# Moving the normalise-and-rescale step of each output tile three schedule steps earlier in an attention kernel

## The chip, the cores and the metric

The kernel runs on one core of one Trainium2 chip. The metric is the device time of one execution in microseconds (us), the median of several runs. Engines are named as in the profile: PE is TensorE's matmul stream and PEld its weight loads, DVE is VectorE, ACT is ScalarE, POOL is GpSimd, SP is SyncE, which here only issues DMAs.

## The reference

The input x is (2, 2048, 1024) in float32. One attention layer with 32 heads of 32 elements, a single shared key and value head and a causal mask is followed by a residual and a layer normalisation; a 1024 x 1024 product (written as an FP8-style scaled product with clipping) with a second residual and layer normalisation follows.

```python
q = (x @ wq_w.T + wq_b).reshape(b, t, H, HD)
k = (x @ wk_w.T + wk_b); v = (x @ wv_w.T + wv_b)      # one head each
scores = jnp.einsum('bqhd,bkd->bhqk', q, k1) / jnp.sqrt(HD)
scores = jnp.where(causal, scores, -jnp.inf)
attn = jnp.einsum('bhqk,bkd->bqhd', softmax(scores), v1)
x = layernorm(x + attn.reshape(b, t, H * HD) @ wo_w.T + wo_b)
x_scale = 448 / max|x|;  w_scale = 448 / max|weight|
out = clip(x * x_scale) @ clip(weight * w_scale) / (x_scale * w_scale)
x = layernorm(x + out)
```

## The kernel before

The kernel has three stages: the projections (to about 450 us of the profile), attention with the output projection and the first layer normalisation (450 to 2165 us), and the second product with its normalisation (the rest). The change lies in the middle stage.

**Tiles and steps.** The 4096 rows are 32 query tiles of 128 rows. They are taken in 16 pairs; a pair is one tile near the end of the sequence and one near its start, so that every pair has 17 key tiles in all. A query tile has two groups of 16 heads. One *step* is one group of heads of one query tile against one tile of 128 keys, so a pair has PAIR = 34 steps and the stage has STEPS = 544. Every engine has the same written-out loop `for s in range(STEPS + SLOTS_OVER)`, and executes in it strictly in order:

- PE in iteration s: `scores(s + 1)` (L1146: 4 matmuls into PSUM banks 0 to 3, in two halves), `weigh_values(s - 1)` (L1158: 8 matmul instructions in the trace), at the end of a group `denominators` and `spread_out` (L1168, L1176), and then the *fillers*: pieces of the output projection of an earlier tile (`half_projection`, L1128 and L1131, 25 matmuls for half a tile, spread over six iterations, so about four in each).
- ACT in iteration s: the two halves of `exp` of step s (L697), the copies at the end of a group (L707), `att_hi` of a tile (L712), and the *scale row* of a tile (L716): `res = res * 1/deviation + shift`, 128 x 1024.
- DVE in iteration s: adding the probabilities of step s to `acc` (L926, L930: 128 x 2048, both inputs in SBUF), the two `add_residual` calls of a tile (L909), its statistics (L751, L753), and at the place LARGEST the maximum of its absolute values (L951).
- POOL: the causal mask of a group's first step (L568), `att_lo` of a tile (L573), and for each tile three operations on one column, 128 x 1: add epsilon (L519), power -0.5 (L521), shift (L526), each with a wait on the one before.
- SP: the loads of queries and of the residual `res` (L464), and one step after the scale row the store of `res` to DRAM (L468).

The score banks exist once. `scores(s + 1)` writes its first half only when the first half of `exp(s)` is read out, and the second half likewise:

```python
for p in range(2):
    pe.wait_ge(p_done, 2 * s + p + 1)      # in scores(s): exp(s - 1), half p
```

**Where a tile's work is placed.** `places(q)` gives for tile q the nine steps SPLIT, HALF0, HALF0_END, SUM0, HALF1, HALF1_END, SUM1, SCALE_ROW, LARGEST, counted from the beginning of the next pair. For the first tile of a pair the fillers take steps 7 to 12 and 15 to 20, for the second 24 to 29 and 32 to 37; steps 3 to 6, 13 and 14, 21 to 23 and 30 to 31 of a pair have none. SUM1 (21 and 38) is where DVE adds the second half and makes the statistics and POOL the three small operations. The ACT loop then has

```python
if s in scale_at:
    q = scale_at[s]
    act.wait_ge(ln1, q * LN + LN - 2)      # all three POOL operations of tile q
    nc.scalar.activation(res[:, q % 2], ... scale=moments[:, q % 2, 2:3]).then_inc(ln1, 1)
```

after the two `exp` halves of that step, and the next `exp` is queued behind it. `ln1` counts eight updates per tile (LN = 8): two statistics, the aggregate, three from POOL, the scale row and the maximum.

Of the kernel before, what the change touches and what calls it, by code (L numbers as in the profile page):

```python
# [44 lines left out]
def build(nc, x_t, x, w_qkv, b_qkv, w_o, b_o, w_f, out, B, T, H):  # L45
# [39 lines left out]
    with ctx:  # L85
# [194 lines left out]
        def places(q):  # L280


            p, second = divmod(q, 2)
            if p < len(pairs) - 2:
                names = (21, 24, 29, 30, 32, 37, 38, 43, 45) if second else (4, 7, 12, 13, 15, 20, 21, 26, 28)
                base = (p + 1) * PAIR
            elif p == len(pairs) - 2:
                names = (17, 20, 23, 24, 26, 29, 30, 35, 36) if second else (4, 7, 10, 11, 13, 16, 17, 22, 23)
                base = (p + 1) * PAIR
            else:  # L290
                names = (39, 40, 40, 41, 40, 40, 41, 42, 43) if second else (30, 33, 34, 35, 36, 37, 38, 39, 40)
                base = p * PAIR
            return [base + at for at in names]

        def at_place(name):

            return {places(q)[name]: q for q in range(TILES)}
# [5 lines left out]
        for q in range(TILES):  # L303
            at = places(q)
            for half, first, last in ((0, at[HALF0], at[HALF0_END]), (1, at[HALF1], at[HALF1_END])):
                for place in range(first, last + 1):
                    fillers.setdefault(place, []).append((q, half, place - first, last - first + 1))
# [955 lines left out]
```

## Time and profile before

| | us |
|---|---|
| median of 3 runs | 2567.51 |
| lowest and highest run | 2567.14, 2568.59 |
| the profiled execution, its own time | 2568.59 |
| its span from first to last instruction | 2566.8 |
| PE busy | 2472.8 (96% of the span) |
| DVE, ACT, POOL busy | 1730.6, 1298.5, 791.7 |

The span is 1.8 us shorter than the time of the same execution; the difference lies ahead of the first and behind the last instruction. The times in a timeline are us from the span's start. PEclk is the TensorE clock that was granted, as a share of 2.4 GHz: 1.00 is 2.4 GHz and 0.50 is 1.2 GHz.

### The profile page before, as it was taken

What the parts mean: (1) busy time and instruction counts of PE and PEld (TensorE: products, weight loads), DVE (VectorE), ACT (ScalarE), POOL (GpSimd) and SP (SyncE); (2) the same over time, 40 slices, a digit from 0 to 9 for tenths busy, and PEclk for the clock granted to TensorE, in tenths of its full rate; (3) what the DMA queues carried; (4) which work ended last, traced back from release to release, by engine and by line L of the source; (5) the groups of instructions that cost most, each with busy time, mean ns of one, the idle gap of its engine ahead of it and who ended that gap; (6) DMA issues with size and microseconds to landing.
All of it is one profiled execution on the core that took longest, in us unless ns stands there. A gap on an engine that the chain in (4) does not pass through costs nothing.

```text
span 2566.8 us, 36172 instructions
## 1 busy us (share of the span) xinstructions
PE 2472.8 (96%) x14312; PEld 1525.6 (59%) x14312; DVE 1730.6 (67%) x1293; ACT 1298.5 (51%) x1412; POOL 791.7 (31%) x442
## 2 busy tenths in 40 slices
PE   7999998899999999999999999999999993999998
PEld 5888886345555555555555455555555552888887
DVE  6333336898777787878788778787787763444444
ACT  1222223776667666766676766766676652000000
POOL 2242221122213222332232222222232222565663
PEclk9999999899999999999999999999999996999999
DMA  7334333432311221122222221222121203222221
GB/s 234 135 122 150 136 131 119 109 100 57 69 42 42 63 62 43 42 63 53 53 42 51 64 54 43 50 55 63 42 62 43 51 29 119 74 90 86 94 82 66
DMA packets 150742, 198.01 MB, mean 77 GB/s; under 512 B 8558, under 2 KB 108878, under 8 KB 148558
## 3 DMA queue, kind: packets, MB, share of 16 engines
q1 hardware_dynamic: 126990, 144.71, 21.7%
q10 hardware_dynamic: 23616, 51.39, 5.2%
q8 instruction: 97, 1.59, 0.3%
q14 instruction: 39, 0.32, 0.0%
HBM read 123.72 MB, written 72.35 MB: 76 GB/s over the span
## 4 chain that ended last, share of the span: by engine, by line
PE 92%; DVE 3%; DMA 1%; issue 1%; ACT 1%; POOL 1%; SPq 0%; ACTq 0%; POOLq 0%; DVEq 0%
PE bank L1146 20%; PE bank L1158 20%; PE bank L1131 16%; PE bank L1043 15%; PE bank L1208 14%; PE bank L1176 3%; PE bank L1168 2%; DVE acc L930 1%; PE bank L1197 1%; PE bank L1128 1%; ACT prob L697 1%; PE bank L1029 1%; DMA xt_raw<-x_t 1%; DMA w_stage<-w_qkv 0%; DMA x<-x_d 0%
## 5 line engine op out<-in xcount | busy, mean ns | idle before, releaser
L697 ACT ACTIVATE prob<-bank 128x1024 f32<-128x1024 f32 x1088 | 1054.9, 1022 | 480.7 <-PE bank L1146 478.4
L930 DVE TENSOR_TENSOR acc<-acc,prob 128x2048 f32<-128x2048 f32 x420 | 967.4, 2303 | 103.9 <-ACT prob L697 85.2
L1146 PE MATMUL bank<-q_st,keys 98*128 98x512 f32 x2176 | 636.3, 408 | 14.3 <-issue 10.0
L1158 PE MATMUL bank<-prob,v_t 128*32 128x512 f32 x4352 | 581.1, 606 | 4.2 <-issue 4.2
L1146 PEld LDWEIGHTS bank<-q_st,keys 98*128 98x128 f32 x2176 | 387.0, 189 | 248.8 <-ACT prob L697 160.1
L568 POOL TENSOR_SCALAR_AFFINE_SELECT prob<-prob 128x1024 f32<-128x1024 f32 x128 | 186.8, 1483 | 708.7 <-ACT prob L697 708.7
L1043 PE MATMUL bank<-xt_hi,w_hi 128*128 128x512 f32 x576 | 228.2, 396 | 16.2 <-DVE xt_lo L772 15.5
L926 DVE TENSOR_TENSOR acc<-prob 128x2048 f32<-128x2048 f32 x60 | 137.5, 2291 | 144.6 <-ACT prob L697 124.4
L1043 PE MATMUL bank<-xt_hi,w_lo 128*128 128x512 f32 x576 | 227.4, 395 | 0.0
L1043 PE MATMUL bank<-xt_lo,w_hi 128*128 128x512 f32 x576 | 227.2, 394 | 0.0
L573 POOL TENSOR_TENSOR att_lo<-att,att_hi 128x1024 fp32r<-128x1024 f32 x32 | 88.0, 2749 | 444.0 <-ACT att_hi L712 444.0
L1131 PE MATMUL bank<-wo_hi,att_lo 128*128 128x512 f32 x512 | 214.3, 419 | 0.0
L1131 PE MATMUL bank<-wo_lo,att_hi 128*128 128x512 f32 x512 | 214.1, 418 | 0.0
L1131 PE MATMUL bank<-wo_hi,att_hi 128*128 128x512 f32 x512 | 209.7, 410 | 0.0
L727 ACT ACTIVATE xs_hi<-bank 128x1024 fp32r<-128x1024 f32 x32 | 32.9, 1028 | 347.0 <-DVE y L758 328.6
L1158 PEld LDWEIGHTS bank<-prob,v_t 128*32 128x32 f32 x4352 | 85.9, 108 | 200.5 <-issue 196.7
L1208 PE MATMUL bank<-wf_hi,xs_hi 128*128 128x512 f32 x512 | 202.8, 396 | 0.0
L1208 PE MATMUL bank<-wf_lo,xs_hi 128*128 128x512 f32 x512 | 200.1, 391 | 0.0
L1208 PE MATMUL bank<-wf_hi,xs_lo 128*128 128x512 f32 x512 | 199.8, 390 | 0.0
L642 ACT ACTIVATE raw<-bank,bias 128x512 f32<-128x512 f32 x64 | 44.1, 688 | 291.2 <-PE bank L1043 278.8
L791 DVE CAST part_hi<-raw 128x512 fp32r<-128x512 f32 x64 | 41.7, 651 | 191.7 <-ACT raw L642 177.8
L1131 PEld LDWEIGHTS bank<-wo_lo,att_hi 128*128 128x128 f32 x512 | 96.7, 189 | 95.1 <-issue 82.5
(109 smaller groups left out, 2557.1 us busy)
## 6 DMA issues: line engine op xcount, KB each, us to landing
q_st<-q_hi_d SPq DMA_DIRECT2D x128, 256.0 KB
xt_raw<-x_t SPq DMA_DIRECT2D x16, 1024.0 KB, 6.6
q_hi_d<-part_hi ACTq DMA_DIRECT2D x64, 256.0 KB, 2.1
q_lo_d<-part_lo ACTq DMA_DIRECT2D x64, 256.0 KB, 2.3
q_st<-q_lo_d SPq DMA_DIRECT2D x64, 256.0 KB
res<-x SPq DMA_DIRECT2D x32, 512.0 KB, 6.0
x_d<-res SPq DMA_DIRECT2D x32, 512.0 KB, 2.7
x<-x_d SPq DMA_DIRECT2D x32, 512.0 KB, 3.2
```

What stands on the lines that cost most here:

```text
L568: nc.gpsimd.affine_select(out=tri, in_=tri, compare_op=ALU.is_ge, fill=0.0, base=0, pattern=[[0, 2 * HG], [1, P]], channel_multiplier=-1). ...
L573: nc.gpsimd.tensor_tensor(att_lo[:], att[:, q % TILES_KEPT], att_hi[:].bitcast(F32), ALU.subtract).then_inc(att_cut, 1)
L697: nc.scalar.activation(prob[:, s % SLOTS, 2 * p:2 * p + 2], bank[:, 2 * p:2 * p + 2], ACT.Exp, scale=SCALE).then_inc(p_done, 1)
L926: nc.vector.tensor_tensor(acc[:, n % 2], prob[:, (s - 1) % SLOTS], new, ALU.add).then_inc(acc_done, 2)
L930: nc.vector.tensor_tensor(acc[:, n % 2], acc[:, n % 2], new, ALU.add).then_inc(acc_done, 1)
L1043: last = nc.tensor.matmul(dst, (w_hi, w_lo)[a][:, m, k], (xt_hi[:, r], xt_lo[r])[c][:, k], start=(k == 0 and a == c == 0), stop=(k == KT - ...
L1131: last = nc.tensor.matmul(dst, (att_hi, att_lo)[a][:, k], (wo_hi, wo_lo)[c][:, k, cols], start=False, stop=(at == len(todo) - 1), skip_gro ...
L1146: last = nc.tensor.matmul(bank[:, g].rearrange("p (a n) -> p a n", n=P), keys[:, k // QT, k % QT * P:(k % QT + 1) * P], queries[:, :, g], ...
L1158: last = nc.tensor.matmul(bank[g * HD:(g + 1) * HD, 4 + n % 2], v_t[:, k // QT, k % QT], prob[:, s % SLOTS, g], start=(t == 0), stop=(t == ...
L1168: last = nc.tensor.matmul(bank[c * HD:(c + 1) * HD, DEN_BANK, 0:P], head_col[:, g], acc[:, n % 2, g, c * P:(c + 1) * P], start=(g == 0), s ...
L1176: last = nc.tensor.matmul(bank[:, DEN_BANK, c * P:(c + 1) * P], spread[:, c], r_den[:], start=True, stop=True)
L1208: last = nc.tensor.matmul(bank[:, 4 + 2 * (r % 2) + h], (xs_hi, xs_lo)[a][:, r % 2, k], (wf_hi, wf_lo)[c][:, k, cols], start=(k == 0 and a ...
```

## The change

For all tiles but the last pair's two, the places SCALE_ROW and LARGEST come three steps earlier. For the tiles of the first 14 pairs the scale row goes from 26 to 23 and from 43 to 40 (that is 9 to 6 of the pair after), the maximum from 28 to 25 and from 45 to 42. For the pair before the last, whose tiles are spread over shorter distances, 22 becomes 19 and 35 becomes 32. SUM1 stays, so the scale row follows SUM1 by two steps where it followed it by five. With SCALE_ROW moves the store of `res` on SP, which is issued one step after it. No instruction is added or removed.

```diff
             if p < len(pairs) - 2:
-                names = (21, 24, 29, 30, 32, 37, 38, 43, 45) if second else (4, 7, 12, 13, 15, 20, 21, 26, 28)
+                names = (21, 24, 29, 30, 32, 37, 38, 40, 42) if second else (4, 7, 12, 13, 15, 20, 21, 23, 25)
                 base = (p + 1) * PAIR
             elif p == len(pairs) - 2:
-                names = (17, 20, 23, 24, 26, 29, 30, 35, 36) if second else (4, 7, 10, 11, 13, 16, 17, 22, 23)
+                names = (17, 20, 23, 24, 26, 29, 30, 32, 33) if second else (4, 7, 10, 11, 13, 16, 17, 19, 20)
                 base = (p + 1) * PAIR
```

## Rows read from the trace of the kernel before

**Rows 1.** The page: busy time of each engine.

```profile
PE 2472.8 (96%) x14312; PEld 1525.6 (59%) x14312; DVE 1730.6 (67%) x1293; ACT 1298.5 (51%) x1412; POOL 791.7 (31%) x442
```

**Rows 2.** Busy by stretch: from:to, length, busy time per engine (count), PEclk, DMA.

```profile
600.00:2000.00 1400.00, 1396.89 (x9028) 726.95 (x9027) 1110.91 (x678) 971.87 (x1028) 388.42 (x216) 1.00 0.23 52
```

**Rows 3.** Groups by line, 560 to 2130 us: busy, mean ns, idle before.

```profile
L1146 PE MATMUL bank<-q_st,keys 98*128 98x512 f32 x2016 | 579.9, 404 | 3.7 <-ACT prob L697 3.7
...
L526 POOL TENSOR_SCALAR moments<-moments 128x1 f32<-128x1 f32 x31 | 57.3, 1848 | 6.4 <-POOL moments L521 6.4
...
L716 ACT ACTIVATE res<-res,moments 128x1024 f32<-128x1024 f32 x31 | 38.5, 1243 | 2.8 <-POOL moments L526 2.8
```

**Rows 4.** Timeline around one tile's SUM1 and scale row: start, duration.

```profile
826.09 1.94 ACT L697 ACTIVATE prob<-bank 128x1024 f32<-128x1024 f32 x2 [0.17 <-PE bank L1146]
826.18 0.21 DVE L753 BATCH_NORM_AGGREGATE moments<-stats 128x2 f32<-128x12 f32 x1
826.30 11.85 DVE L930 TENSOR_TENSOR acc<-acc,prob 128x2048 f32<-128x2048 f32 x5
826.59 2.07 POOL L519 TENSOR_SCALAR moments<-moments 128x1 f32<-128x1 f32 x1 [2.15 <-DVE moments L753]
...
826.62 1.07 PE L1158 MATMUL bank<-prob,v_t 128*32 128x512 f32 x8
...
827.62 1.20 PE L1146 MATMUL bank<-q_st,keys 98*128 98x512 f32 x4
828.07 0.31 PEld L1146 LDWEIGHTS bank<-q_st,keys 98*128 98x128 f32 x2 [0.16 <-ACT prob L697]
828.47 1.94 ACT L697 ACTIVATE prob<-bank 128x1024 f32<-128x1024 f32 x2 [0.45 <-PE bank L1146]
...
828.84 2.56 POOL L521 TENSOR_TENSOR moments<-moments,exponent 128x1 f32<-128x1 f32 x1 [0.18 <-POOL moments L519]
...
831.60 1.89 POOL L526 TENSOR_SCALAR moments<-moments 128x1 f32<-128x1 f32 x1 [0.21 <-POOL moments L521]
831.75 1.94 ACT L697 ACTIVATE prob<-bank 128x1024 f32<-128x1024 f32 x2 [1.34 <-PE bank L1146]
...
833.58 1.25 ACT L716 ACTIVATE res<-res,moments 128x1024 f32<-128x1024 f32 x1
...
834.80 1.94 ACT L697 ACTIVATE prob<-bank 128x1024 f32<-128x1024 f32 x2
```

**Rows 5.** Timeline, another tile: POOL's last operation with DVE idle.

```profile
2057.87 0.27 POOL L526 TENSOR_SCALAR moments<-moments 128x1 f32<-128x1 f32 x1 [0.21 <-POOL moments L521]
```

**Rows 6.** Timeline at a tile's SUM1, second pattern.

```profile
617.06 1.94 ACT L697 ACTIVATE prob<-bank 128x1024 f32<-128x1024 f32 x2 [0.63 <-PE bank L1146]
...
618.00 2.57 POOL L521 TENSOR_TENSOR moments<-moments,exponent 128x1 f32<-128x1 f32 x1 [0.18 <-POOL moments L519]
```

**Rows 7.** The same, third pattern.

```profile
722.13 1.94 ACT L697 ACTIVATE prob<-bank 128x1024 f32<-128x1024 f32 x2 [1.51 <-PE bank L1146]
...
723.02 1.89 POOL L526 TENSOR_SCALAR moments<-moments 128x1 f32<-128x1 f32 x1 [0.21 <-POOL moments L521]
```

**Rows 8.** The same, fourth pattern.

```profile
1341.53 1.94 ACT L697 ACTIVATE prob<-bank 128x1024 f32<-128x1024 f32 x2 [0.18 <-PE bank L1146]
...
1343.34 2.09 POOL L526 TENSOR_SCALAR moments<-moments 128x1 f32<-128x1 f32 x1 [0.21 <-POOL moments L521]
```

**Rows 9.** Timeline: the first matmul after an early idle stretch of PE.

```profile
45.44 0.80 PE L1029 MATMUL bank<-sq,head_sum 128*128 128x512 f32 x1 [3.73 <-ACT sq L644]
```

**Rows 10.** The same, at the end of the attention stage.

```profile
2127.59 0.77 PE L1128 MATMUL bank<-bo_parts,share 128*128 128x512 f32 x1 [7.20 <-POOL att_lo L573]
```

**Rows 11.** Busy by stretch after these two (columns as in the second group).

```profile
2128.00:2133.00 5.00, 5.00 (x13) 3.84 (x13) 0.00 (x0) 0.00 (x0) 0.00 (x0) 0.50 0.09 34
2135.00:2140.00 5.00, 5.00 (x24) 4.14 (x23) 0.69 (x1) 0.00 (x0) 0.00 (x0) 1.00 0.00 0
45.50:51.30 5.80, 5.80 (x14) 4.60 (x15) 5.54 (x2) 1.20 (x2) 5.71 (x3) 0.50 0.80 257
```

## The prediction

> **What bounds the kernel now.** I read the page's table of engines first. PE is busy for 96% of the span, ACT for 51%, DVE for 67% [rows 1]. The view by stretch makes this sharper for the stage in which the change lies: between 600 and 2000 us PE is busy for 1396.9 of 1400 us at a granted clock of 1.00 [rows 2]. The groups by line then say how well the other engines keep ahead of it: in the whole attention stage the score matmuls waited for ACT for only 3.7 us in 2016 matmuls, and the 31 scale rows with a mean of 1243 ns had to wait for POOL for 2.8 us in all [rows 3]. So PE sets the time, every microsecond by which something holds PE up is added to the end, and nothing done by ACT, DVE or POOL can give much back: the 3.7 us are all there is to gain from feeding the scores sooner.
>
> The one surprising row of that view is POOL's. Its operations on a single column of 128 values take 1848 ns on average [rows 3], where the same instruction took 0.27 us in a moment at which DVE had no accumulation to do [rows 5]. The timeline around one tile shows why. DVE runs its additions to acc back to back from 826.30, five in 11.85 us, that is 2.37 us each, so they end at about 828.6, 831.0 and 833.4; the first POOL operation starts at 826.59 and ends at 828.66, the second ends at 831.40 and the third at 833.49 [rows 4]. Each of the three small operations ends just after one of the big additions. What looks like a chain of three trifles is in truth a chain 6.9 us long.
>
> **The change, part by part.** The number of instructions is the same; only places in the loops differ. 30 of the 32 tiles are moved.
>
> *The scale row on ACT.* Now it starts at 833.58, 0.09 us after POOL's third operation, and ends at 834.83; the next exp starts at 834.80, so as good as at once, and the exps before it show idle times of 0.45 and 1.34 us which come from PE [rows 4]. It costs nothing where it is: it stands among steps with fillers, four matmuls in each (24 such in 5 us [rows 11], so 0.8 us a step), in which PE has that much more to do. Counting the pairs of exp halves backwards from it, 831.75 is place 26, 828.47 place 25, 826.09 place 24. Its new place is 23, so in front of the pair at 826.09. There ACT is ready at 825.92 (0.17 us of idle before 826.09), but POOL's chain has not even begun: the aggregate that it needs starts at 826.18. ACT executes in order, so it stands at the wait, and exp of place 24 stands behind it.
>
> When does the chain end then? The additions for places 22 and 23 are at hand, since those exps are over; they are the ones that start at 826.30 and 828.67, and the first two POOL operations end as before, at 831.40. The third addition, however, needs the exp that is held up. DVE has nothing to add, and POOL's third operation takes 0.27 us [rows 5] in place of 1.89: from 831.60 to 831.87. ACT follows 0.09 us later and needs 1.24 us, so the exp starts at 833.20 and not at 826.09: 7.1 us later.
>
> This is the place where a rule is worth holding against the row. The Trainium skill, "SBUF — State Buffer", section "SBUF: two separate sides", says that VectorE and GpSimd lock a shared pair of ports for a whole instruction and that a VectorE operation counts when it has two inputs in SBUF; by it the third operation is short once no addition runs. If one took the row's 1.89 us for what the operation itself needs, the stall would be 8.7 us. The last row of the fifth group has the operation itself at 0.27 us, so rule and trace agree, and the sum goes by the row.
>
> *What it does to PE.* In that iteration PE has the second half of weighing (826.62, 1.07 us, ends 827.69) and then scores for place 25 at 827.62, whose first half needs the first half of exp 24 and whose second half started at 828.07, 0.16 us after an idle wait on ACT [rows 4]. The second half is thus already tied to ACT, and the delay passes to PE undiminished. Behind it in PE's order stand the next weighing and all fillers; none of it can be done in the meantime, and later there is no slack to make it up, since PE is the bound.
>
> The 30 tiles fall into patterns by what DVE does between the aggregate and the third operation; I went through all of them in the timeline. 18 have the rows of group 4 (two of these with the second operation short and the third long, which ends within 0.4 us of the same): 18 x 7.1 = 128. Four are as in [rows 6]: POOL's second operation ends at 620.57, the third 0.5 us later (a gap of 0.22 us and 0.27 us), the scale row ends 1.33 us after that at 622.4, and the exp stood at 617.06: 5.3 us each, 21. Four are as in [rows 7]: the third operation ends at 724.91 under an addition that is already running, plus 1.33 is 726.24, against 722.13: 4.1 each, 16. Two as in [rows 8]: 1345.43 plus 1.33 is 1346.76, against 1341.53: 5.2 each, 10. For one tile of the last but one pair the third operation ends at 2058.14 [rows 5], ahead of the wait; it costs at most the 1.24 us of the scale row and I count 0. The other holds up the last exp of the stage, behind which PE has fillers; I count 3, between 0 and 7. The sum of the stalls is 128 + 21 + 16 + 10 + 3 = 178 us.
>
> *The clock.* PE would stand idle from 827.69 to about 834.2 (exp at 833.20 and its first half, 0.97 us, half of 1.94): 6.5 us, which is 0.6 less than the delay; for the other patterns 3.5 to 4.7 us. The trace shows what an idle stretch does. After 3.73 us of idle the clock stood at 0.50 for at least the following 5.8 us, that is at 1.2 GHz in place of 2.4; after 7.20 us of idle it stood at 0.50 until at least 5.4 us past the restart, and 13 matmuls were begun in 5 us, where later 24 were [rows 9 to 11]. Work that PE does at 0.50 therefore takes 24/13 as long, and of each microsecond 0.46 is lost. In the first microsecond after the stall PE waits for the exp's second half anyway. I take 5.0 us at the low clock for each stall, a little under both rows, so 4.0 x 0.46 = 1.9 us. The 18 long stalls lie between the two idle stretches for which the rows show a fall; of the ten short ones, at or just under the shorter, I take half. 23 x 1.9 = 44 us. Bounds: nothing, if the clock stays up, and 28 x 2.2 = 62, with the 5.8 us of the first row each.
>
> The Trainium skill, "TensorE: Matmul & The Clock Gate", section "HAM oscillation — how this bites in real kernels", warns of just this shape, a regular wait of some microseconds after which each piece of work starts at the lower clock. What it would add here is the 44 us of this part, and without it the sum ends at 178.
>
> *The maximum on DVE and the store on SP.* The maximum (by estimate 1.2 us, half of an addition of twice its size) now stands in the second step after the stall, among fillers, when DVE is idle anyway; nothing waits for it but the load of a residual buffer more than ten steps later. The store's issue on SP comes sooner or at the same time, and the buffer it frees is wanted as late. Should the maximum put DVE behind, it delays acc, which POOL and PE want only at a group's end: 0, and at most 1.2 us in the few tiles whose group ends there.
>
> *Sum.* 178 + 44 = 222 us. Against the profiled execution's own 2568.6 us this gives 2791 us; its time is 1.1 us above the median of the runs, so 2790 is as good. I say 2791.
>
> **The rivals.**
>
> *The stalls come, but the clock stays at 1.00.* For it: only one idle stretch near 4 us is in the trace, and the two in the rows lie in other stages. Against it: the stretch of 7.20 us is in the same stage with the same fillers behind it. Time: 2568.6 + 178 = 2747.
>
> *POOL's last operation is not relieved.* If POOL's column operations stay at 1.9 us even with DVE idle, the 18 long stalls and the four of the second pattern are 1.6 to 1.8 us longer: 22 x 1.6 = 35, so 2826. Only [rows 5] speak against it, but plainly.
>
> *The stalls are short.* If POOL did all three operations at the unhindered pace, three times 0.27 us [rows 5] with two gaps of 0.2, so 1.2 us, ACT would be held from 825.92 to 827.9 and the exp would start at 829.1, 3.0 us late; 28 x 3.0 = 84 and, with idle stretches below any row that shows a fall, no price for the clock: 2653. It needs DVE to leave the two additions undone that are due at that moment.
>
> *The other side: no slower or faster.* The mechanism would be that PE has work enough ahead of the blocked scores to cover the wait. It has 1.07 us of weighing; the point from which it decides is 7.1 us. The gain would be what ACT now holds up, 3.7 us at most, and the time 2565. The rows show PE's order and leave no room for it.
>
> **How the numbers follow.** Chances: forecast 0.72, clock stays up 0.12, POOL not relieved 0.05, short stalls 0.08, no slower 0.03. 0.2% of the time, 5 us, is about what this kernel's runs can tell from no change. The range should reach from the case without the clock's fall, 2747 less some 10 us for patterns taken too high, to the case in which the clock's price is at its upper bound (2809) or POOL's relief fails (2826): 2738 to 2832. Faster by over 0.2%: 0.01; within: 0.02; slower: 0.97.
>
> **What would show it right or wrong.** In the profile of the changed kernel the scale row (L716) should have an idle time of about 6 us before it with POOL's L526 as its releaser, some 28 times, 140 us or more in all; the mean of L526 should fall from 1848 ns; PE's scores should show idle times of 6.5 us released by ACT's exp; the granted clock between 600 and 2000 us should fall below 1.00, with dips of some 5 us behind the stalls, and the period of a tile should grow by 9 us in the first pattern. If the scale row shows no idle time, POOL's chain ended sooner than worked out; if it does and the scores don't, PE had cover that I did not see; if the clock stays at 1.00, the 44 us are wrong.

## The result and the profile after

The changed kernel takes 2794.97 us (median of 4 runs, 2790.87 to 2800.56) against 2567.88 us for the kernel before on the same chip, a ratio of 1.0886 with a 95% interval of 1.0866 to 1.0906: 227 us or 8.9% slower, where 2791 was forecast. The profiled execution took 2800.5 us, at the slow end of these runs, with a span of 2798.8 us; it is 232 us longer in span than the one of before.

First the page of the changed kernel, its table of engines and its chain:

```profile
PE 2545.9 (91%) x14312; PEld 1553.7 (56%) x14312; DVE 1731.8 (62%) x1293; ACT 1298.5 (46%) x1412; POOL 728.2 (26%) x442
...
PE 80%; DVE 6%; POOL 5%; issue 4%; ACT 2%; DMA 1%; SPq 0%; POOLq 0%; ACTq 0%; DVEq 0%
```

PE has the same 14312 matmuls as in [rows 1] but 73 us more of busy time, which is the first sign of a lower clock; the work of ACT and DVE is unchanged, and POOL has become 64 us *shorter*. POOL and DVE together are 11% of the chain that ended last.

The groups by line between 560 and 2330 us, to be read against [rows 3]:

```profile
L1146 PE MATMUL bank<-q_st,keys 98*128 98x512 f32 x2012 | 605.4, 419 | 158.8 <-ACT prob L697 158.8
...
L716 ACT ACTIVATE res<-res,moments 128x1024 f32<-128x1024 f32 x29 | 35.9, 1239 | 151.4 <-POOL moments L526 151.4
...
L526 POOL TENSOR_SCALAR moments<-moments 128x1 f32<-128x1 f32 x29 | 19.4, 669 | 6.0 <-POOL moments L521 6.0
```

The scale row itself is as long as before (1239 ns). What is new is the idle time ahead of it, 151.4 us with POOL's last operation as the releaser, where it was 2.8; and the scores' wait for ACT, 158.8 us where it was 3.7. POOL's last operation fell from a mean of 1848 to 669 ns. The view of waits gives their number and longest case:

```profile
PE bank L1146 <- ACT prob L697: 158.8, 50, 6.4
ACT res L716 <- POOL moments L526: 151.4, 28, 6.0
```

These are 28 waits of ACT, as many as the long and the short stalls that were counted in the working; one more, of the pair before the last, comes after this window. The timeline of one of the 28, a tile of the first pattern, against [rows 4] (start, duration, engine, line):

```profile
913.59 0.21 DVE L753 BATCH_NORM_AGGREGATE moments<-stats 128x2 f32<-128x12 f32 x1
913.72 4.66 DVE L930 TENSOR_TENSOR acc<-acc,prob 128x2048 f32<-128x2048 f32 x2
914.00 2.07 POOL L519 TENSOR_SCALAR moments<-moments 128x1 f32<-128x1 f32 x1 [2.15 <-DVE moments L753]
914.04 1.07 PE L1158 MATMUL bank<-prob,v_t 128*32 128x512 f32 x8
916.25 2.55 POOL L521 TENSOR_TENSOR moments<-moments,exponent 128x1 f32<-128x1 f32 x1 [0.18 <-POOL moments L519]
919.01 0.27 POOL L526 TENSOR_SCALAR moments<-moments 128x1 f32<-128x1 f32 x1 [0.21 <-POOL moments L521]
919.31 1.24 ACT L716 ACTIVATE res<-res,moments 128x1024 f32<-128x1024 f32 x1 [5.99 <-POOL moments L526]
920.46 1.92 ACT L697 ACTIVATE prob<-bank 128x1024 f32<-128x1024 f32 x2
...
921.51 2.13 PE L1146 MATMUL bank<-q_st,keys 98*128 98x512 f32 x4 [6.40 <-ACT prob L697]
922.40 4.71 DVE L930 TENSOR_TENSOR acc<-acc,prob 128x2048 f32<-128x2048 f32 x2 [4.03 <-ACT prob L697]
923.58 1.94 PE L1158 MATMUL bank<-prob,v_t 128*32 128x512 f32 x8
```

It is to be read from top to bottom as a chain. DVE has two additions at hand and no third; POOL's first two operations end just after them, the third takes 0.27 us; ACT has stood for 5.99 us; the exp follows at once, PE's scores after half of it, and PE has been idle for 6.40 us. The eight matmuls of the weighing behind them then take 1.94 us, where they took 1.07. The view by stretch says why, and for the whole stage (columns as in [rows 2]):

```profile
917.90:921.40 3.50, 0.00 (x0) 0.00 (x0) 0.48 (x1) 2.09 (x3) 1.17 (x2) 0.50 0.00 0
921.50:927.90 6.40, 6.39 (x18) 3.19 (x19) 5.37 (x3) 2.81 (x3) 0.00 (x0) 0.50 0.19 77
928.20:931.00 2.80, 2.80 (x17) 1.38 (x16) 0.42 (x2) 1.94 (x2) 0.00 (x0) 1.00 0.00 0
600.00:2000.00 1400.00, 1268.93 (x7829) 651.99 (x7827) 963.92 (x590) 842.65 (x890) 288.27 (x188) 0.94 0.20 45
```

PE ran out of work at about 915.1. In the last 3.5 us of its wait the clock is at 0.50 (1.2 GHz), and it stays there for 6.4 us after PE has work again. Over the stage it is 0.94 where [rows 2] have 1.00, and in the same 1400 us PE began 7829 matmuls where it had begun 9028.

### The profile page after: what moved, and what is told of

Read it like the earlier page. It is cut to its first block, busy times and chain, and to the rows that moved or that the text cites. A ratio compares the mean times of both kernels' runs of the same rounds, so it can differ in the third digit from the quotient of the medians.

```text
span 2798.8 us, 36168 instructions
## 1 busy us (share of the span) xinstructions
PE 2545.9 (91%) x14312; PEld 1553.7 (56%) x14312; DVE 1731.8 (62%) x1293; ACT 1298.5 (46%) x1412; POOL 728.2 (26%) x442
## 4 chain that ended last, share of the span: by engine, by line
PE 80%; DVE 6%; POOL 5%; issue 4%; ACT 2%; DMA 1%; SPq 0%; POOLq 0%; ACTq 0%; DVEq 0%
PE bank L1146 17%; PE bank L1158 17%; PE bank L1131 15%; PE bank L1043 13%; PE bank L1208 13%; POOL moments L521 2%; POOL moments L519 2%; PE bank L1176 2%; ACT prob L697 2%; PE bank L1168 2%; DVE acc L930 2%; DVE stats L751 1%; PE bank L1128 1%; PE bank L1197 1%; DVE res L909 1%
## 5 line engine op out<-in xcount | busy, mean ns | idle before, releaser
L1146 PE MATMUL bank<-q_st,keys 98*128 98x512 f32 x2176 | 662.3, 422 | 171.0 <-ACT prob L697 159.4
L1146 PEld LDWEIGHTS bank<-q_st,keys 98*128 98x128 f32 x2176 | 399.5, 196 | 416.5 <-ACT prob L697 325.4
L1158 PE MATMUL bank<-prob,v_t 128*32 128x512 f32 x4352 | 605.1, 629 | 6.6 <-issue 3.4
L568 POOL TENSOR_SCALAR_AFFINE_SELECT prob<-prob 128x1024 f32<-128x1024 f32 x128 | 159.3, 1269 | 996.3 <-ACT prob L697 996.3
L1131 PE MATMUL bank<-wo_hi,att_hi 128*128 128x512 f32 x512 | 217.3, 424 | 0.0
L1131 PEld LDWEIGHTS bank<-wo_hi,att_lo 128*128 128x128 f32 x512 | 100.0, 195 | 95.6 <-issue 79.5
```

What stands on the lines that cost most here:

```text
L568: nc.gpsimd.affine_select(out=tri, in_=tri, compare_op=ALU.is_ge, fill=0.0, base=0, pattern=[[0, 2 * HG], [1, P]], channel_multiplier=-1). ...
L1131: last = nc.tensor.matmul(dst, (att_hi, att_lo)[a][:, k], (wo_hi, wo_lo)[c][:, k, cols], start=False, stop=(at == len(todo) - 1), skip_gro ...
L1146: last = nc.tensor.matmul(bank[:, g].rearrange("p (a n) -> p a n", n=P), keys[:, k // QT, k % QT * P:(k % QT + 1) * P], queries[:, :, g], ...
L1158: last = nc.tensor.matmul(bank[g * HD:(g + 1) * HD, 4 + n % 2], v_t[:, k // QT, k % QT], prob[:, s % SLOTS, g], start=(t == 0), stop=(t == ...
```

## The experiments

Eight kernels, each beside the kernel before on the same chip. In every case the times are medians, and the interval is that of the ratio to the kernel before, which took 2567.3 us beside the first four and 2568.0 us beside the last four. The changes of places are shown for the tiles of the first 14 pairs; those of the pair before the last move by as many steps.

**Is it the scale row or the maximum?**

```diff
-names = (..., 38, 43, 45) if second else (..., 21, 26, 28)
+names = (..., 38, 40, 45) if second else (..., 21, 23, 28)
```

> Only the scale row is moved as in the change (26 to 23, 43 to 40, 22 to 19, 35 to 32); the maximum stays at its old place. Theory (ACT held at the scale row by POOL's chain): as the changed kernel, 2795 us within 8. Rival (part of the loss comes from the maximum standing earlier on DVE): below 2785.

Measured: 2795.86 us, ratio 1.0892 (1.0874 to 1.0910). This is within 1 us of the changed kernel; no cost of the maximum's three steps can be seen, and the loss comes from the scale row and the store of `res` that follows it by one step.

**A staircase: two steps earlier, one step earlier.**

```diff
-names = (..., 43, 45) if second else (..., 26, 28)
+names = (..., 41, 45) if second else (..., 24, 28)   # the second run: 42 and 25
```

> The scale row two steps earlier than before (24, 41, 20, 33), the maximum as before. Theory: in the first pattern ACT is ready at 828.0, POOL's chain ends at 833.5 under an addition that now does run, the next exp is 6.3 us late, PE has 1.0 us of fillers to cover it: 5.3 us for 18 tiles, 3.3 for four, 0.7 for four, 1.5 for two, 114 us, and an idle stretch of 4.8 us in the 18 that takes the clock down at 2.1 us each, 38 us: 2720. Rival (each step earlier costs the same, a third of 227 us): also 2720, so this one decides only together with the next.

Measured: 2712.47 us, ratio 1.0568 (1.0550 to 1.0586).

> The scale row one step earlier than before (25, 42, 21, 34), the maximum as before. Theory: ACT is ready at 830.4, the chain ends at 833.5, the next exp is 3.05 us late and PE covers 0.8 of it: 2.2 us for 18 tiles, 0.2 for four, nothing for the others, 41 us, idle stretches of 1.7 us, which leave the clock up: 2609. Rival (same cost for each step): 2643. Rival (the clock falls here too): 2645.

Measured: 2629.71 us, ratio 1.0248 (1.0231 to 1.0266). The first run is 8 us under the theory's number, which was its rival's too. The second is 21 us above the theory and 13 to 15 us under its two rivals (equal steps, or a fall of the clock after every stall), so it lies between them and my price was too low. The steps cost 62, 83 and 83 us. The waits of the second run, 560 to 2160 us, show the mechanism all the same, 22 waits of up to 3.1 us, which is what was worked out for the 18 tiles of the first pattern and the four of the second:

```profile
ACT res L716 <- POOL moments L526: 58.0, 22, 3.1
PE bank L1146 <- ACT prob L697: 31.5, 47, 1.6
```

What I had wrong is in its timeline and its view by stretch:

```profile
889.71 0.73 PE L1146 MATMUL bank<-q_st,keys 98*128 98x512 f32 x2 [1.49 <-ACT prob L697]
890.62 1.07 PE L1146 MATMUL bank<-q_st,keys 98*128 98x512 f32 x2 [0.18 <-ACT prob L697]
```

```profile
891.00:894.00 3.00, 3.00 (x11) 0.70 (x10) 2.90 (x2) 1.61 (x2) 0.00 (x0) 0.50 0.00 0
895.00:898.00 3.00, 3.00 (x18) 1.53 (x17) 0.72 (x2) 1.94 (x2) 0.00 (x0) 1.00 0.22 66
```

PE was idle for only 1.49 us, and still the clock was at 0.50 afterwards: 11 matmuls begun in 3 us instead of 18. I had written that such stretches leave the clock up. It fell behind 10 of the 16 idle stretches of 1.49 to 1.64 us ahead of the scores, and the mean clock from 600 to 2000 us was 0.99. At the 1.75 us for each fall that is worked out below, ten falls would be 18 of the missing 21 us, which is an estimate.

**How much is the clock?** The wait is left as it is and PE is given something to do in it. The extra matmuls write to the bank into which the output projection starts afresh in the same iteration.

```diff
+def keep_busy(q):
+    pe.wait_ge(y_read, 2 * q)
+    for _ in range(18 if q - 1 in (14, 15) else 15 if (q - 1) % 16 < 4 else 26):
+        nc.tensor.matmul(bank[:, Y_BANK], share[:], bo_parts[:, 0:512], start=True, stop=True, skip_group_check=True)
+half0_at = {places(q)[HALF0]: q for q in range(1, TILES - 2)}
 for s in range(-1, STEPS + SLOTS_OVER):
+    if s in half0_at:
+        keep_busy(half0_at[s])
     if s + 1 < STEPS:
         scores(s + 1)
```

> The changed kernel, with extra matmuls on PE ahead of the scores that are held up, their result overwritten by the output projection that begins in that iteration: 26 in the long stalls (5.9 us at 0.228), 15 or 18 in the shorter ones. The stalls stay, but PE is not idle in them. Theory (28 dips of the clock cost 2.0 us each): some 650 matmuls more make it 55 us faster than the changed kernel, 2740, granted clock 1.00 in the stage. Rival (the lost time is all waiting, the clock costs nothing because PE is waiting anyway): 2795 or more.

Measured: 2746.11 us, ratio 1.0694 (1.0676 to 1.0712): with 650 matmuls more than the changed kernel it is 49 us faster. Its timeline and its stage:

```profile
844.33 6.19 PE L1183 MATMUL bank<-bo_parts,share 128*128 128x512 f32 x26
845.55 2.56 POOL L521 TENSOR_TENSOR moments<-moments,exponent 128x1 f32<-128x1 f32 x1 [0.18 <-POOL moments L519]
848.31 0.27 POOL L526 TENSOR_SCALAR moments<-moments 128x1 f32<-128x1 f32 x1 [0.21 <-POOL moments L521]
848.61 1.24 ACT L716 ACTIVATE res<-res,moments 128x1024 f32<-128x1024 f32 x1 [5.99 <-POOL moments L526]
...
850.81 0.73 PE L1146 MATMUL bank<-q_st,keys 98*128 98x512 f32 x2 [0.30 <-ACT prob L697]
```

```profile
600.00:2000.00 1400.00, 1386.80 (x8654) 749.74 (x8656) 996.78 (x610) 873.10 (x923) 295.40 (x193) 1.00 0.20 46
```

ACT waits the same 5.99 us, the scores are as late as ever, but PE was busy until 0.30 us before them and the granted clock is 1.00 over the stage. So 227 us divide into some 178 us of waiting and 49 us of work at the lower clock (50 us, if the run with the scale row alone, which stands beside the same measurements, is taken for the changed kernel). The theory's 2740 is 6 us off.

**Is PE's order what makes the stall cost its full length?** In the 30 iterations concerned the scores are issued last.

```diff
-if s + 1 < STEPS:
+if s + 1 < STEPS and s not in held:
     scores(s + 1)
 if 1 <= s <= STEPS:
     weigh_values(s - 1)
 ...
+if s + 1 < STEPS and s in held:
+    scores(s + 1)
```

> The changed kernel, but in the 30 iterations in which PE would stand at the held-up scores, the weighing and the fillers of that iteration are put ahead of the scores. Theory (PE stands only because its order has the blocked scores in front): the work of 2.0 us fits into the stall; after it the next scores come sooner, but are tied to exp again, so 1.3 us is won in each of 28 stalls, and eight short stalls shrink below 2 us and leave the clock up: about 2745. Rival (the fillers wait for the same thing, so the order does not matter): 2795.

Measured: 2762.98 us, ratio 1.0761 (1.0744 to 1.0777). 32 us are won, so the work behind the scores was indeed free to run and was kept back by the order. The theory had 50: 36 for the order and the rest for eight short stalls that would leave the clock up. They did not: the clock fell in 27 of the 28. The 36 of the order were about right. The stage still has a mean clock of 0.94, and ACT's waits are the same 151.5 us:

```profile
600.00:2000.00 1400.00, 1316.13 (x7992) 667.93 (x7992) 981.93 (x601) 861.85 (x910) 291.55 (x190) 0.94 0.20 45
```

**Is POOL slow because of DVE?** DVE takes over the first and the third small operation and waits for POOL's power between them, so that for this moment there is no addition. Places as in the changed kernel.

```diff
 # DVE, after bn_aggr at SUM1
+dve.wait_ge(ln1, q * LN + 3)
+nc.vector.tensor_scalar(m[:, 1:2], m[:, 1:2], LN_EPS, None, ALU.add).then_inc(ln1, 1)
+dve.wait_ge(ln1, q * LN + 5)
+nc.vector.tensor_scalar(m[:, 3:4], m[:, 0:1], m[:, 2:3], -1.0, ALU.mult, ALU.mult).then_inc(ln1, 1)
 # POOL at SUM1
-inverse_deviation(moments[:, q % 2], ln1, q * LN)
-shift_of(moments[:, q % 2], ln1, q * LN)
+pool.wait_ge(ln1, q * LN + 4)
+nc.gpsimd.tensor_tensor(moments[:, q % 2, 2:3], moments[:, q % 2, 1:2], exponent[:], ALU.pow).then_inc(ln1, 1)
```

> The changed kernel with the same places, but the first and third of the three small operations are done by DVE, which waits for POOL's power in between, so that no addition runs meanwhile. Theory (POOL's small operations take 1.9 to 2.6 us only because DVE's additions hold them up): the power takes 0.57 us, the chain ends about 1.6 us after the aggregate and not 5.7, the next exp is 3.2 us late and not 7.0, the idle stretch of PE about 2.6 us, so the clock falls in some: 2568 plus 28 x 3.2 and 20 for the clock, 2675. Rival (the small operations are slow by themselves in this stage): above 2760.

Measured: 2642.65 us, ratio 1.0299 (1.0283 to 1.0314), 152 us faster than the changed kernel with the same places. Its timeline:

```profile
828.59 0.21 DVE L753 BATCH_NORM_AGGREGATE moments<-stats 128x2 f32<-128x12 f32 x1
828.84 0.15 DVE L950 TENSOR_SCALAR moments<-moments 128x1 f32<-128x1 f32 x1
...
829.07 0.56 POOL L577 TENSOR_TENSOR moments<-moments,exponent 128x1 f32<-128x1 f32 x1 [2.22 <-DVE moments L950]
829.66 0.21 DVE L952 TENSOR_SCALAR moments<-moments 128x1 f32<-128x1 f32 x1 [0.67 <-POOL moments L577]
...
829.91 1.24 ACT L716 ACTIVATE res<-res,moments 128x1024 f32<-128x1024 f32 x1 [1.58 <-DVE moments L952]
```

The same power on the same 128 values takes 0.56 us with no addition beside it and 2.55 us under one. The chain from the aggregate to the scale row is 1.3 us long instead of 5.7, and ACT's wait 1.58 us instead of 5.99. All 32 powers of this kernel take between 0.55 and 0.60 us.

In the 18 tiles of the first pattern the next exp is thus late by 1.58 + 1.24 less about 0.26 that it waited before or overlaps, 2.6 us and not the 3.2 expected: 18 times 0.6 is 11 of the 32 us by which the run beat its forecast. The ten tiles of the other patterns were counted at 3.2 us too, and that was wrong. There ACT waited 0.28 us at most, as in

```profile
618.74 1.24 ACT L716 ACTIVATE res<-res,moments 128x1024 f32<-128x1024 f32 x1 [0.25 <-DVE moments L952]
```

so that their exps were at most 1.5 us late, which is another 17 us or more. What is left is small and has not been separated.

**With the short chain, is an earlier place free?** The same edit with the scale row at 24 (41, 20, 33).

> As the run before, with the scale row at 24 (41, 20, 33) and the maximum at its old place. Theory: the chain ends before ACT is through with exp of place 24, the scale row alone makes the next exp 0.9 us late, and PE has 1.0 us of cover: 2568, within 8, where the same place with POOL's long chain took 2712. Rival (three steps between SUM1 and the scale row are too few whatever the chain): above 2650.

Measured: 2565.93 us, ratio 0.9990 (0.9981 to 0.9999). At the same place the long chain took 2712 us. So it is not the distance of three steps that costs but the length of the chain. The run is 2 us below the kernel before and its interval only just misses 1; that is too little to be called a gain.

**Is there anything to be had from PE's own steps?** The one slack that the trace of before had shown beside this.

```diff
-names = (21, 24, 29, ...) if second else (4, 7, 12, ...)
+names = (21, 23, 29, ...) if second else (4, 6, 12, ...)
```

> The kernel before, with the first half of each tile's output projection spread over seven iterations and not six, beginning one earlier (6 and 23; 19 in the pair before the last). In the trace of before the period of iteration 6 and of 23 is 2.39 us though PE has 2.1 us of work in it, because scores wait for exp. Theory (PE's slack is only in steps without fillers): 0.29 us won in each, 30 times, 9 us: 2559. Rival (the switch between kinds of matmuls eats it): 2567.

Measured: 2565.71 us, ratio 0.9994 (0.9985 to 1.0003). There is no difference, as the rival's number had it, but its reason is at most a part. The scores at the head of the iteration that now has fillers, before and in this run:

```profile
825.23 1.46 PE L1146 MATMUL bank<-q_st,keys 98*128 98x512 f32 x4
...
824.78 1.47 PE L1146 MATMUL bank<-q_st,keys 98*128 98x512 f32 x4
```

Without a wait for exp between their halves four such matmuls take 1.09 us. In PE's order the fillers stand behind the scores of their iteration, so the added ones come after this wait and cannot fill it. The next scores take 1.09 us where they took 1.20, and the one further iteration with fillers costs 0.10 us, since a first filler takes 0.33 us until the next one starts and the others 0.23. From these scores to the first ones after the fillers it is 20.98 us before and 21.01 us here. None of the kernels tried is clearly faster than the one before.

## Why the prediction was right

By its own steps:

*PE is the bound and what holds it up is added to the end.* Right: the scores' wait for ACT grew by 155 us, and the stage by that and the clock.

*The first two of the three small operations last as long as DVE's additions, and ACT is held until 831.96 where it was ready at 825.92, 6.0 us.* Right: the wait was 5.99 us. The cause is shown by experiment: with no addition beside it the power takes 0.56 us. The Trainium skill, "SBUF — State Buffer", section "SBUF: two separate sides", describes this as an exclusive lock on a shared pair of ports; the 0.56 and 2.55 us agree with it.

*The third operation is relieved once DVE has nothing to add.* Right: 0.27 us, as taken from [rows 5]. This is 37 of the 64 us by which POOL's busy time fell; nearly all of the rest is in the causal masks (L568, 190 us before and 162 us after), which I had not foreseen.

*The patterns.* ACT's waits were 5.99 us in the first, with an exp that begins 7.0 us late (5.99 + 1.24, less 0.09 of overlap and the 0.17 that it waited before) where 7.1 was worked out. In the others they were 4.6, 4.3 and 4.1 us, which makes exps late by 5.2, 4.0 and 5.1 us where 5.3, 4.1 and 5.2 were worked out. 28 waits were counted and 28 found; the tile for which I counted 3 us let PE stand for 3.25 us, and the one for which I counted 0 had no wait. The sum of the stalls was 178 and the kernel with filled waits, which keeps the stalls and no loss of clock, stands 179 us above before (2746.1 less 2567.3). That the two agree to a microsecond is better than the parts deserve: the filled waits are not filled exactly, and PE still waits 15 us for ACT in that kernel's stage.

*The clock.* The mechanism was right, the size a little off: 44 forecast, 49 measured. The step that missed is the count. I gave half of the ten short stalls no fall, being close to the shortest idle stretch for which I had a row. In the record of the granted clock it fell in all 28, at the short ones too (3.67 to 4.54 us of idle). The trace of before could have warned me, since it has falls behind far less:

```profile
544.60 1.06 PE L1158 MATMUL bank<-prob,v_t 128*32 128x512 f32 x8 [1.32 <-issue]
546.79 1.94 PE L1168 MATMUL bank<-acc,head_col 128*32 128x128 f32 x32 [1.12 <-DVE acc L930]
```

```profile
546.40:553.00 6.60, 6.21 (x45) 3.35 (x46) 6.46 (x5) 1.94 (x2) 3.23 (x2) 0.50 0.78 169
395.00:402.80 7.80, 7.80 (x58) 6.55 (x57) 4.57 (x9) 3.13 (x5) 0.00 (x0) 1.00 0.33 93
403.00:406.30 3.30, 3.30 (x10) 2.53 (x9) 2.18 (x4) 0.00 (x0) 0.00 (x0) 0.50 0.00 0
```

At 546 us two idle stretches of 1.32 and 1.12 us had gone ahead. At 403 us the profile shows PE busy without a gap for the 7.8 us before, 2.2 us of them with 32 matmuls of only 32 columns, so the length of an idle stretch is not all that decides. Per fall the price was 49/28 = 1.75 us and not 1.9, so the two errors went against each other. The same misjudgement was made in two experiments, where I again let short stretches go free: by the counts above it is, by estimate, most of what the run at place 25 and the one with the scores last were above their expected times. The Trainium skill, "TensorE: Matmul & The Clock Gate", section "HAM oscillation — how this bites in real kernels", had the pattern right in kind, a lower clock after each regular wait, and this case puts 49 of 227 us on it.

*The maximum and the store.* Right at 0, as far as it shows: 2795.9 us with the maximum left in place, and in the last run but one the store came two steps earlier without a loss. The store was not moved alone.

The rivals: the clock staying up would have been 2747, and the kernel in which it does stay up, with PE kept busy, took 2746. POOL not relieved is refuted by the 0.27 us. Short stalls would have been 2653; they came about only once DVE was made to stand aside. That kernel took 2643 us, but not by the rival's sum: only 18 of its stalls were left, of 2.0 us of idle for PE, and the clock fell in 14 of them. Nothing speaks for a cover on PE's side that I did not see: its order held back what could have run, 32 us of it.

## What to carry to other kernels

Before moving an operation earlier in an engine that works in order, find out when its inputs are complete in the trace, not how many steps lie between, and look at what queues behind the wait: here a 1.2 us operation that nobody needed early held up the exp on which the bound engine lives. Small operations on GpSimd need not be small while VectorE adds two operands from SBUF: here operations on 128 values took 1.9 to 2.6 us beside additions of 2.3 us, and 0.27 and 0.56 us without. A stall of the tensor engine can cost more than its length: here the work after each ran at 1.2 GHz for some microseconds, and filling the stalls even with useless matmuls won 49 us.

## What was not expected of the hardware

The granted clock fell after idle stretches far shorter than those that I had rows for: it was at 0.50 after one of 1.49 us (11 matmuls begun in 3 us, later 18), though after only 10 of 16 such stretches. In the changed kernel it fell in all 28 stalls and was still at 0.50 for 6.4 us after the restart in the one shown. What decides in the short cases stays open. And adding matmuls whose result is thrown away made a kernel faster, by 1.7%.
